# Second layer's expert mix as products with diagonal matrices on TensorE, and 56 of 64 normalisations on ScalarE by scale and bias, each engine's order rewritten

## The chip, the cores and the metric

One Trainium2 chip, one of its cores. The time is the device time of one execution in microseconds (us), the median of the runs shown. A core has five engines that run their own instruction streams in order and meet through semaphores: TensorE (PE, its weight loads apart as PEld), VectorE (DVE), ScalarE (ACT), GpSimd (POOL) and SyncE (SP, which here only issues DMAs).

## The reference, cut to what matters

```
for layer in (0, 1):                       # x is (4, 512, 128) float32
    xn = (x - mean(x)) / sqrt(var(x) + 1e-5)        # over the last axis
    x  = x + cross_attention(xn, ctx, bias, mask)   # 16 heads of 8, 77 keys
    xn = (x - mean(x)) / sqrt(var(x) + 1e-5)
    x  = x + experts(xn)
# layer 0: router, top 2 of 8 experts with capacity, expert = gelu(x wi) wo
# layer 1: gates, top 2 of 10 (8 true), then
combine_w = ...                                     # (tokens, 8), mostly zeros
expert_out = einsum('td,edh->teh', x, expert_w) + expert_b
out = einsum('te,teh->th', combine_w, expert_out)   # all 8 experts, weighted
```

## The kernel before, in words

The four batches of 512 tokens go through each layer in turn: eight *runs*, 0 to 3 in layer 0 and 4 to 7 in layer 1 (run 4 + b is batch b). A run is an attention part and an experts part, each on NT = 4 tiles of 128 tokens.

**Attention of a run.** `a_stats` (DVE) takes mean and variance, `a_rstd` (POOL, L395 and L399) the inverse deviation, `a_norm` (DVE, L1605) writes `a_xn`, one instruction for a tile; TensorE turns it (L1033), ScalarE copies it out (L662), TensorE makes the queries (L1039). Then for each tile: scores on TensorE (L1061, L1065), bias and row maximum on DVE (L1657, L1659), the maximum taken off on POOL (`shift`, L445), exp on ScalarE (L675), the probabilities turned on TensorE (L1080), copied by ScalarE (L683), weighed with the values on TensorE (L1099), `invert` and `normalise` on DVE (L1664, L1669), the projection (L1105), `add_residual` on DVE (L1676).

**Experts of a run.** `f_stats`, `f_rstd`, `f_norm` (again L1605, into `f_xn`) and the turn (L1121) make the normalised `f_xT`. A chain of some twenty small DVE instructions then chooses the experts (L1717 to L1803 and L1823 to L1850); in layer 0 its `oh` (L1769) is awaited by TensorE's `positions` (L1151). Layer 0 goes on with dispatch, `up`, gelu (L700), `down` and a gather through memory. In layer 1 all eight experts are computed for every tile by two products of 128x512 (L1251), experts 0 to 3 into the PSUM bank HBK and 4 to 7 into EBK. DVE weighs the first four, one `scalar_tensor_tensor` each that also adds to `acc` (`weigh_expert`, L1887), ScalarE weighs the other four (`scale_experts`, L725) and POOL adds these three times (`sum_experts`, L478 to L483). A product into a bank waits until DVE or ScalarE is done with the tile before. `acc` starts as the bias product plus x (`start_acc`, L1868). The last run has a bank for every product.

**What sets the order.** Nothing is scheduled at run time. For each engine the functions of all runs stand in one hand-set list at the end of its block, and each waits on semaphores only, so an instruction that waits holds up all that stands behind it on its engine. The runs overlap: while run 4 is in its attention, run 3 is in its experts. All of layer 0's experts are issued on TensorE before `expert_bias(4)` (L1225), with which the second layer's experts begin.

## Time and profile before

| | |
|---|---|
| median of 3 runs | 368.87 us (365.4 to 370.41) |
| the profiled execution | 371.24 us, of which 369.5 us from first to last instruction (span) |
| busy: PE, DVE, POOL, ACT | 301.3, 288.1, 200.7, 182.2 us |
| mean granted clock of TensorE | 0.919 of full speed |

The times of single instructions below come from the one profiled execution; the span is what they add up to, and 1.74 us lie outside it. An engine's idle time is put down in brackets to the instruction that ended it. The granted clock is 1 where TensorE runs at its upper level of 2.4 GHz, 0.5 at the lower of 1.2 GHz; a value between is a stretch with both.

### The profile page before, as it was taken

The numbers are of one execution on the slowest core, as the hardware profiler recorded it, in microseconds if no ns is written. First come the engines' busy times: TensorE is split into PE (matmuls) and PEld (weight loads), VectorE is DVE, ScalarE is ACT, GpSimd is POOL, SyncE is SP. The second block draws the span as 40 slices with busy tenths as digits, with TensorE's granted clock in tenths as the row PEclk, the third lists the DMA queues.
The fourth block names the chain that finished last, engine by engine and source line by source line (L and its number), as shares of the span: only waits on it lengthen the run. The fifth ranks groups of instructions, "written<-read, shape, count | busy, mean of one in ns | idle before, by whom it ended". The sixth has DMA issues, their size and how long they took to land.

```text
span 369.5 us, 8707 instructions
## 1 busy us (share of the span) xinstructions
PE 301.3 (82%) x3436; PEld 222.0 (60%) x3441; DVE 288.1 (78%) x659; ACT 182.2 (49%) x343; POOL 200.7 (54%) x218
## 2 busy tenths in 40 slices
PE   3697878999978996879897797996888788978870
PEld 2295656758857685768676676884535554653420
DVE  4479879979897478977979869568799999987561
ACT  3133523446945574917664627774364525641431
POOL 6264447824633465806782605778298717733515
PEclk9858999999998999989989879997899899988985
DMA  7993588233205100000100000121100000000000
GB/s 185 248 357 86 160 231 213 50 98 90 60 9 174 44 23 22 31 16 16 45 16 14 16 16 3 38 66 30 29 15 3 2 30 0 2 29 2 0 28 31
DMA packets 29756, 23.34 MB, mean 63 GB/s; under 512 B 2741, under 2 KB 27155, under 8 KB 29715
## 3 DMA queue, kind: packets, MB, share of 16 engines
q1 hardware_dynamic: 28691, 20.68, 19.7%
q0 software_dynamic: 1024, 2.10, 2.2%
q8 instruction: 27, 0.44, 0.5%
q14 instruction: 14, 0.11, 0.1%
HBM read 19.63 MB, written 3.15 MB: 62 GB/s over the span
## 4 chain that ended last, share of the span: by engine, by line
DVE 39%; issue 19%; PE 18%; POOL 15%; SPq 4%; ACT 3%; DMA 2%; POOLq 0%; DVEq 0%; ACTq 0%
DVE SC L1657 7%; POOL shared L496 6%; PE PB L1099 5%; POOL SC L445 5%; DVE mx L1659 4%; DVE acc L1887 3%; DVE rc L1664 3%; DVE a_xn L1605 3%; DVE f_xn L1605 3%; PE SP L1080 2%; SPq L234 2%; PE HBK L1251 2%; ACT PT L683 1%; PE EBK L1200 1%; DVE X L1855 1%
## 5 line engine op out<-in xcount | busy, mean ns | idle before, releaser
L445 POOL TENSOR_TENSOR SC<-SC,mx 128x1232 f32<-128x1232 f32 x32 | 72.0, 2250 | 91.3 <-DVE mx L1659 91.2
L683 ACT COPY PT<-SP 128x512 f32<-128x512 f32 (+1 forms) x96 | 44.1, 525 | 31.6 <-PE SP L1080 25.3
L1080 PE MATMUL SP<-ident,SC 128*128 128x128 f32 x320 | 45.2, 289 | 9.3 <-ACT SC L675 4.9
L675 ACT ACTIVATE SC<-SC 128x1232 f32<-128x1232 f32 x32 | 39.4, 1233 | 26.5 <-POOL SC L445 26.2
L1080 PEld LDWEIGHTS SP<-ident,SC 128*128 128x128 f32 x320 | 38.5, 150 | 17.0 <-ACT SC L675 8.3
L1659 DVE TENSOR_REDUCE mx<-SC 128x16 f32<-128x1232 f32 x32 | 46.0, 1436 | 1.1
L496 POOL DMA_INDIRECT shared<-slab,rows x32 | 32.8, 1024 | 16.2 <-issue 8.6
L1664 DVE RECIPROCAL rc<-PB 128x128 f32<-128x128 f32 x32 | 30.3, 947 | 9.6 <-PE PB L1099 9.6
L1186 PE MATMUL HBK<-ein,wi_s 128*128 128x128 f32 x256 | 35.9, 284 | 0.0
L1099 PE MATMUL PB<-PT,VB 128*32 128x128 f32 x768 | 31.1, 301 | 4.9 <-DVE X L1676 2.7
L1061 PE MATMUL SP<-KB,qT 32*128 32x308 f32 x256 | 28.5, 493 | 7.5 <-ACT PT L683 3.9
L1186 PEld LDWEIGHTS HBK<-ein,wi_s 128*128 128x128 f32 x256 | 31.7, 194 | 3.3 <-issue 1.6
L1200 PE MATMUL EBK<-wo_s,hT 128*64 128x128 f32 x512 | 33.2, 285 | 0.0
L1200 PEld LDWEIGHTS EBK<-wo_s,hT 128*64 128x64 f32 x512 | 29.3, 143 | 3.1 <-issue 1.7
L1099 PE MATMUL PB<-PT,rowmask 128*32 128x128 f32 x768 | 30.7, 299 | 0.0
L1657 DVE TENSOR_TENSOR SC<-SP,BI 128x1232 f32<-128x1232 f32 x16 | 22.8, 1427 | 8.8 <-PE SP L1065 8.7
L1657 DVE TENSOR_TENSOR SC<-SP,amp 128x1232 f32<-128x1232 f32 x16 | 22.9, 1430 | 8.4 <-PE SP L1061 8.4
L1099 PEld LDWEIGHTS PB<-PT,VB 128*32 128x32 f32 x768 | 21.4, 119 | 12.1 <-DVE X L1676 5.7
L700 ACT ACTIVATE hT<-HBK 128x512 f32<-128x512 f32 x32 | 19.1, 596 | 18.2 <-PE HBK L1186 18.0
L1099 PEld LDWEIGHTS PB<-PT,rowmask 128*32 128x32 f32 x768 | 24.7, 122 | 0.4
L725 ACT ACTIVATE weighed<-EBK,cw 128x128 f32<-128x128 f32 x52 | 14.8, 368 | 18.6 <-PE EBK L1251 15.1
L1605 DVE TENSOR_SCALAR f_xn<-X,f_mv,f_rs 128x128 f32<-128x128 f32 x32 | 18.1, 625 | 5.5 <-POOL f_rs L399 5.4
(188 smaller groups left out, 564.9 us busy)
## 6 DMA issues: line engine op xcount, KB each, us to landing
BI<-in_fside_Bx16xSxS SPq DMA_DIRECT2D x8, 1232.0 KB, 6.9
wi_s<-in_L_ffn_wi SPq DMA_DIRECT2D x1, 2048.0 KB, 9.0
slab<-W SPq DMA_DIRECT2D x16, 128.0 KB, 1.7
X<-in_x SPq DMA_DIRECT2D x4, 256.0 KB, 4.0
out<-acc SPq DMA_DIRECT2D x3, 256.0 KB, 2.1
MI<-in_mask_BxSxS_ik SPq DMA_DIRECT2D x8, 77.0 KB, 6.0
ew_s<-in_L_ffn_expert_w SPq DMA_DIRECT2D x1, 512.0 KB, 4.3
shared<-slab,rows POOLq DMA_INDIRECT x32, 2.6
```

Source lines behind the costliest of these rows:

```text
L445: g.tensor_tensor(S4, S4, m4, ALU.subtract).then_inc(s["shifted"], 1)
L496: g.indirect_dma_start(out=G[:, i, k, :], out_offset=None, in_=slab, in_offset=bass.IndirectOffsetOnAxis(ap=rows[:, i, k:k + 1], axis=0), ...
L675: sc.activation(S3, S3, ACT.Exp).then_inc(s["probs"], 1)
L683: sc.copy(PT[:, c0:c1, :].rearrange("p c t -> p (c t)"), SP[:, n, 0:(c1 - c0) * P]).then_inc(s["PTs"], 1)
L1080: last = te.transpose(SP[:, n, (c - c0) * P:(c - c0 + 1) * P], SC[i % 2][:, c * P:(c + 1) * P], ident[:])
L1099: last = te.matmul(PB[32 * q:32 * (q + 1), m * P:(m + 1) * P], w, PT[:, c, :], start=(k == mine[0]), stop=(k == mine[-1]))
L1186: last = te.matmul(HBK[:, c * P:(c + 1) * P], wi_s[:, e, c * P:(c + 1) * P], ein[:, e].rearrange("p g c -> p (g c)"), start=True, stop=True)
L1200: last = te.matmul(EBK[q * CAP:(q + 1) * CAP, g * D:(g + 1) * D], hT[(2 * k + q) % 4][:, c, g, :], wo_s[:, 2 * k + q, c, :], start=(c == 0 ...
L1605: v.tensor_scalar(xn[:, i, :], x_of(run, layer)[:, i, :], mv[:, i, 0:1], rs[:, i:i + 1], ALU.subtract, ALU.mult).then_inc(s[pre + "_xnok"], 1)
L1657: v.tensor_tensor(o, i0, i1, ALU.add).then_inc(s["added"], 1)
L1659: v.tensor_reduce(mx[i % 2][:].rearrange("p (u h) -> p u h", u=2), heads_of(S_), AX.X, ALU.max)\
L1664: v.reciprocal(rc[:], PB[:, P:2 * P]).then_inc(s["recips"], 1)
```

## The change

Three things change; what is computed stays.

**Normalisations.** 14 of the 16 calls (56 of 64 instructions) go from DVE to ScalarE, as Identity with scale 1/sd and bias -mean/sd. POOL has two more small instructions in each of the 16 `rstd` calls to make that bias. `a_norm(0)` and `f_norm(7)` stay on DVE.

**Expert mix of runs 4 to 6.** POOL writes for each tile eight diagonal matrices with the weights (`spread_weights`, two instructions of 128x512). Both halves of the experts go through the one bank HBK, and ScalarE copies each half to SBUF unscaled (`copy_experts`). TensorE multiplies each of the eight diagonals with its expert's 128x128 output and adds the product in EBK, on top of the bias that is already there (`mix`). DVE adds x once for a run (`finish`). `weigh_expert`, `start_acc`, `scale_experts` and `sum_experts` remain for run 7 alone.

**Order.** All five lists are rewritten. On SyncE the load of the last bias tile now stands behind the four stores of run 0's experts.

```
-                return HBK[:], EBK[:]
+                return HBK[:], HBK[:]
...
-            def rstd(aggr, mv, ve, rs, okv, okr, run):
+            def rstd(aggr, mv, ve, rs, nm, nb, okv, okr, run):
...
+                g.tensor_scalar(nm[:], mv[:, :, 0], -1.0, None, ALU.mult)
                 g.tensor_scalar(ve[:], mv[:, :, 1], EPS, None, ALU.add).then_inc(s[okv], 1)
...
                 g.tensor_tensor(rs[:], ve[:], half[:], ALU.pow).then_inc(s[okr], 1)
+                pool.wait_ge(s[okr], 2 * run + 1)
+                g.tensor_tensor(nb[:], nm[:], rs[:], ALU.mult).then_inc(s[okr], 1)
...
+            def spread_weights(f, i):
+                t = NT * batch_of(f) + i
+                pool.wait_ge(s["n_route"], ROUTE1 * (batch_of(f) + 1))
+                if t >= 2:
+                    pool.wait_ge(s["n_mix"], t - 1)
+                for n in range(2):
+                    e0, e1 = NE // 2 * n, NE // 2 * (n + 1)
+                    g.tensor_tensor(DG[i % 2][:, e0:e1, :], ident[:].unsqueeze(1).broadcast_to([P, NE // 2, P]),
+                                    cw[:, i, e0:e1].unsqueeze(2).broadcast_to([P, NE // 2, P]),
+                                    ALU.mult).then_inc(s["n_diag"], 1)
...
+            def scaled_norm(pre, rs, nb, xn, run):
...
+                act.wait_ge(s[pre + "_rstd"], 2 * run + 2)
+                x_in = sl(X, batch_of(run)).rearrange("p o i d -> p (o i) d")
+                for i in range(NT):
+                    sc.activation(xn[:, i, :], x_in[:, i, :], ACT.Identity, bias=nb[:, i:i + 1],
+                                  scale=rs[:, i:i + 1]).then_inc(s[pre + "_xnok"], 1)
...
+            def copy_experts(f, i, n):
+                t = NT * batch_of(f) + i
+                act.wait_ge(s["n_eo"], 2 * t + n + 1)
+                if n == 0 and t >= 2:
+                    act.wait_ge(s["n_mix"], t - 1)
+                sc.copy(Y[i % 2][:, NE // 2 * n:NE // 2 * (n + 1), :].rearrange("p e d -> p (e d)"), HBK[:])\
+                    .then_inc(s["n_copied"], 1)
...
             def experts(f, i):
...
-                            pe.wait_ge(s[("n_used", "n_scaled")[n]], NT * m + i)
...
+                            pe.wait_ge(s["n_copied"], t)
...
+            def mix(f, i):
+                t = NT * batch_of(f) + i
+                if i == 0:
+                    pe.wait_ge(s["n_bias"], batch_of(f) + 1)
+                pe.wait_ge(s["n_copied"], 2 * t + 2)
+                pe.wait_ge(s["n_diag"], 2 * t + 2)
+                for e in range(NE):
+                    last = te.matmul(EBK[:, i * D:(i + 1) * D], DG[i % 2][:, e, :], Y[i % 2][:, e, :],
+                                     start=False, stop=(e == NE - 1), skip_group_check=True)
+                last.then_inc(s["n_mix"], 1)
...
+            def finish(f):
+                m = batch_of(f)
+                dve.wait_ge(s["n_mix"], NT * (m + 1))
+                if m > 0:
+                    dve.wait_ge(s["st_out"], 16 * m)
+                v.tensor_tensor(acc[:].rearrange("p i d -> p (i d)"), EBK[:],
+                                sl(X, m).rearrange("p o i d -> p (o i) d"), ALU.add).then_inc(s["n_out"], 1)
...
             kept_inverse(7)
+            finish(6)
             weights(7)
             weigh_expert(7, 0, 0)
```

Three places of the order. TensorE, from the bias product of run 4 on (L1225 and L1230 turn the weights and multiply the bias, L1251 are the experts of one tile, the rest is attention of run 6). Before:

```order
L1225 MATMUL EBK<-ident,cw 32x128
L1230 MATMUL EBK<-eb_s,cwT 128x512
L1061 MATMUL SP<-KB,qT 128x308 x4
L1251 MATMUL HBK<-ew_s,f_xT 128x512
L1251 MATMUL EBK<-ew_s,f_xT 128x512
L1080 MATMUL SP<-ident,SC 128x128 x10
L1105 MATMUL PB<-WT,oT 128x128
L1251 MATMUL HBK<-ew_s,f_xT 128x512
L1251 MATMUL EBK<-ew_s,f_xT 128x512
```

and with the change (L1342 are the experts, L1354 the mix):

```order
L1317 MATMUL EBK<-ident,cw 32x128
L1322 MATMUL EBK<-eb_s,cwT 128x512
L1155 MATMUL SP<-KB,qT 128x308 x4
L1199 MATMUL PB<-WT,oT 128x128
L1342 MATMUL HBK<-ew_s,f_xT 128x512 x2
L1155 MATMUL SP<-KB,qT 128x308 x4
L1342 MATMUL HBK<-ew_s,f_xT 128x512 x2
L1354 MATMUL EBK<-Y,DG 128x128 x8
L1342 MATMUL HBK<-ew_s,f_xT 128x512 x2
L1174 MATMUL SP<-ident,SC 128x128 x10
L1354 MATMUL EBK<-Y,DG 128x128 x8
```

The two halves of a tile stand next to each other in all twelve pairs, now on one bank, with nothing of another part between them; a mix follows one or more pairs later.

VectorE in the choice of experts of run 2, before:

```order
L1754 TENSOR_TENSOR r_q<-r_p,r_m 128x4x8
L1605 TENSOR_SCALAR a_xn<-X,a_mv,a_rs 128x128 x4
L1760 TENSOR_TENSOR r_k<-r_q,rank 128x4x8
L1765 TENSOR_REDUCE r_s<-r_k 128x4
L1769 TENSOR_TENSOR oh<-r_k,r_s 128x4x8
```

and with the change:

```order
L1871 TENSOR_TENSOR r_q<-r_p,r_m 128x4x8
L1781 RECIPROCAL rc<-PB 128x128
L1877 TENSOR_TENSOR r_k<-r_q,rank 128x4x8
L1882 TENSOR_REDUCE r_s<-r_k 128x4
L1886 TENSOR_TENSOR oh<-r_k,r_s 128x4x8
```

The normalisation of run 4 is gone from between the small instructions; an `invert` stands there.

ScalarE around the copies of run 5's experts, with the change (L783 are the copies, L735 exp, L743 the copies of turned probabilities, L723 a normalisation, L710 the copy of the turned `f_xn`):

```order
L783 COPY Y<-HBK 128x512 x2
L735 ACTIVATE SC<-SC 128x2x616
L783 COPY Y<-HBK 128x512 x2
L743 COPY PT<-SP 128x512 x2
L743 COPY PT<-SP 128x256
L723 ACTIVATE f_xn<-X,f_nb,f_rs 128x128 x4
L735 ACTIVATE SC<-SC 128x2x616
L743 COPY PT<-SP 128x512 x2
L743 COPY PT<-SP 128x256
L783 COPY Y<-HBK 128x512 x2
L735 ACTIVATE SC<-SC 128x2x616
L783 COPY Y<-HBK 128x512
```

A copy of experts that comes due while ScalarE stands at an exp or a normalisation waits for it. Over the whole list, exp and gelu change places less often: ScalarE loads an activation table 25 times before and 19 times with the change.

## Rows read from the trace of the kernel before

**Rows 1.** The page, busy time of each engine, its share of the span.

```profile
PE 301.3 (82%) x3436; PEld 222.0 (60%) x3441; DVE 288.1 (78%) x659; ACT 182.2 (49%) x343; POOL 200.7 (54%) x218
```

**Rows 2.** Windows: length, busy of PE, PEld, DVE, ACT, POOL; clock; DMA share; GB/s.

```profile
20.00:266.30 246.30, 211.95 (x2736) 171.54 (x2740) 196.64 (x402) 134.92 (x220) 134.10 (x119) 0.93 0.25 71
266.30:354.60 88.30, 73.84 (x653) 43.15 (x649) 77.89 (x213) 38.88 (x98) 50.07 (x59) 0.94 0.04 12
354.60:369.50 14.90, 4.62 (x7) 1.19 (x7) 5.10 (x17) 4.46 (x17) 6.52 (x12) 0.59 0.06 19
```

**Rows 3.** Waits of PE from 20 to 266.3 us: us in total, times, longest.

```profile
PE EBK L1151 <- DVE oh L1769: 8.7, 4, 3.7
PE PB L1105 <- DVE oT L1669: 5.0, 3, 2.5
PE SP L1080 <- DVE SC L1657: 4.4, 4, 1.8
PE SP L1080 <- ACT SC L675: 4.3, 3, 2.0
PE MB L1121 <- DVE f_xn L1605: 3.9, 3, 2.1
```

**Rows 4.** Timeline, PE: first and last of the eight stalls behind a normalisation.

```profile
32.89 2.32 PE L1080 MATMUL SP<-ident,SC 128*128 128x128 f32 x10 [1.77 <-DVE SC L1657]
...
256.08 0.80 PE L1105 MATMUL PB<-WT,oT 128*128 128x128 f32 x2 [2.50 <-DVE oT L1669]
```

**Rows 5.** Timeline at 155 to 159 us: start, length, engine, instruction.

```profile
155.33 2.25 POOL L445 TENSOR_TENSOR SC<-SC,mx 128x1232 f32<-128x1232 f32 x1
155.34 3.08 DVE L1605 TENSOR_SCALAR a_xn<-X,a_mv,a_rs 128x128 f32<-128x128 f32 x4
...
159.03 0.18 PE L1151 MATMUL EBK<-oh,incl 128*128 128x16 bf16 x1 [3.70 <-DVE oh L1769]
```

**Rows 6.** Line L1605: durations in ns, min/median/max, first and last start.

```profile
L1605 DVE TENSOR_SCALAR f_xn<-X,f_mv,f_rs x32: 332/344/2271, 60.1 to 339.3; 128x128 f32<-128x128 f32 x32
```

**Rows 7.** Windows of line L1605 alone: length, DVE busy, clock, DMA.

```profile
20.00:266.30 246.30, 28.03 (x44) 0.93 0.25 71
266.30:354.60 88.30, 9.07 (x16) 0.94 0.04 12
```

**Rows 8.** Costliest groups: busy us, mean ns of one, idle before and its releaser.

```profile
L1887 DVE SCALAR_TENSOR_TENSOR acc<-HBK,cw,acc 128x128 f32<-128x128 f32 x51 | 17.5, 343 | 5.2 <-PE HBK L1251 4.3
L714 ACT ACTIVATE shared<-shared,gate 128x128 f32<-128x128 f32 x32 | 10.2, 395 | 1.8 <-DMA shared<-slab,rows 1.8
L683 ACT COPY PT<-SP 128x512 f32<-128x512 f32 x64 | 34.6, 592 | 29.4 <-PE SP L1080 23.1 <-PE PB L1099 6.2
L503 POOL TENSOR_TENSOR shared<-shared 128x512 f32<-128x512 f32 x4 | 5.1, 1264 | 2.0 <-ACT shared L714 1.9
L1868 DVE TENSOR_TENSOR acc<-EBK,X 128x512 f32<-128x512 f32 x3 | 2.0, 670 | 0.4 <-PE EBK L1230 0.4
L675 ACT ACT_TABLE_LOAD x8 | 10.3, 1283 | 0.1
```

**Rows 9.** Timeline, PE: four products of 128x128 in f32, and what followed.

```profile
128.15 1.05 PE L1186 MATMUL HBK<-ein,wi_s 128*128 128x128 f32 x8
129.13 0.86 PE L1099 MATMUL PB<-PT,VB 128*32 128x128 f32 x24
```

**Rows 10.** Timeline: a copy by ScalarE between two instructions of PE.

```profile
266.58 0.26 ACT L731 COPY cwT<-EBK 32x128 f32<-32x128 f32 x1 [2.64 <-PE EBK L1225]
...
266.98 0.66 PE L1230 MATMUL EBK<-eb_s,cwT 32*128 32x512 f32 x1 [0.44 <-ACT cwT L731]
```

**Rows 11.** Waits of PE from 266.3 to 354.6 us: us in total, times, longest.

```profile
PE HBK L1251 <- DVE acc L1887: 3.5, 5, 1.1
PE HBK L1251 <- DVE acc L1868: 1.5, 3, 0.8
```

**Rows 12.** The page, DMA issues: times, KB each, us from issue to landing.

```profile
out<-acc SPq DMA_DIRECT2D x3, 256.0 KB, 2.1
```

More of the change, by code:

```diff
@@ L171, in bass_xattn_moe_twice @@
         weighed = [sb(f"weighed{n}", [P, 2, 2, D])[:] for n in range(2)]
+        Y = [sb(f"Y{n}", [P, NE, D]) for n in range(2)]
+        DG = [sb(f"DG{n}", [P, NE, P]) for n in range(2)]
         pairs = sb("pairs", [P, 2, D])[:]
@@ L308, in store @@
             def store(b):
-                sp.wait_ge(s["n_done"], NT * (b + 1))
+                sp.wait_ge(s["n_out"], b + 1)
                 sp.dma_start(out_v[bass.ds(b, 1)].rearrange("o p g r d -> (o p) g r d"),
                              acc[:].rearrange("p (g r) d -> p g r d", g=2)).then_inc(s["st_out"], 16)
-            for b in range(B):
-                for k in range(NE // 2):
-                    keep(run_of(0, b), k)
-            for b in range(B - 1):
-                store(b)
+            load_mask(2, 0)
+            load_bias(2, 0)
+            load_mask(2, 1)
+            load_bias(2, 1)
+            load_mask(3, 0)
+            load_bias(3, 0)
+            load_mask(3, 1)
+            keep(0, 0)
+            keep(0, 1)
+            keep(0, 2)
+            keep(0, 3)
+            load_bias(3, 1)
+            keep(1, 0)
+            keep(1, 1)
+            keep(1, 2)
+            keep(1, 3)
+            keep(2, 0)
+            keep(2, 1)
+            keep(2, 2)
+            keep(2, 3)
+            keep(3, 0)
+            keep(3, 1)
+            keep(3, 2)
+            keep(3, 3)
+            store(0)
+            store(1)
+            store(2)
             for g in range(2):
-                sp.wait_ge(s["n_done"], NT * (B - 1) + 2 * (g + 1))
+                sp.wait_ge(s["n_done"], 2 * (g + 1))
                 sp.dma_start(out_v[B - 1, :, g], acc[:, 2 * g:2 * g + 2, :]).then_inc(s["st_out"], 16)
@@ L1353, in _ @@
             turn(2, 3, 1)
+            positions(1)
+            up(0, 7)
+            project(2, 2, 0)
+            query(3, 0)
+            down(0, 3)
+            dispatch(1, 0)
             dispatch(1, 1)
-            project(2, 2, 0)
             attn_scores(3, 0, 0)
@@ L1501, in _ @@
             expert_bias(5)
+            experts(5, 0)
+            project(6, 3, 1)
             attn_scores(7, 1, 1)
-            experts(5, 0)
             experts(5, 1)
@@ L1506, in _ @@
             turn(7, 0, 1)
-            project(6, 3, 1)
+            mix(5, 0)
             attn_scores(7, 2, 1)
             weigh_values(7, 0)
+            mix(5, 1)
+            f_xTr(6)
             turn(7, 1, 0)
@@ L1584, in statistics @@
             def statistics(pre, st, mv, run, layer, i0, i1):
+                if run > 0 and i0 == 0:
+                    dve.wait_ge(s[pre + "_aggr"], NT * run)
                 for i in range(i0, i1):
@@ L2016, in _ @@
             f_stats(2, 0, 3, 4)
-            f_norm(2, 0)
+            within(1)
+            softmax_max(3, 1, 0)
             softmax_max(3, 2, 0)
+            invert(3, 0)
+            normalise(3, 0)
+            of_expert(1)
             row(1)
-            add_mixture(0)
-            a_stats(4, 1)
             gates(1)
@@ L2037, in _ @@
             is_best(2, 1)
-            a_norm(4, 1)
+            invert(3, 1)
             ranked(2, 1)
@@ L2142, in _ @@
             first_best(4, 1)
+            invert(5, 2)
+            normalise(5, 2)
             pick(4, 1)
@@ L2265, in _ @@
             is_best(6, 1)
-            invert(7, 2)
             ranked(6, 1)
-            normalise(7, 2)
             first_best(6, 1)
@@ L2276, in _ @@
             divisor(6)
+            finish(5)
             kept_inverse(6)
             weights(6)
+            invert(7, 2)
+            normalise(7, 2)
+            add_residual(7, 2, 1)
             f_stats(7, 1, 0, 3)
```

811 lines of the change are left out of this document (388 added, 423 removed).

## The prediction, made before the changed kernel ran

> **What bounds the kernel now.** I read the page's busy times first: TensorE 301.3 us of a span of 369.5, VectorE 288.1, GpSimd 200.7, ScalarE 182.2 [rows 1]. Two engines carry the kernel, so work that moves from one to the other is not free. Next the windows, cut where the change cuts the program: at 266.3 us TensorE begins the second layer's experts, at 354.6 us it begins the bias product of the last run. Up to 266.3 us (the long stage) TensorE is busy for 211.95 of 246.30 us and VectorE for 196.64. From there to 354.6 us (the mix stage) VectorE is busy for 77.89 of 88.30 us, 88%, and TensorE for 73.84; in the last 14.90 us neither is full [rows 2]. Then the waits of TensorE: in the long stage four groups that VectorE ended make 8.7 + 5.0 + 4.4 + 3.9 = 22.0 us of its 34.4 us of idle time, and exp on ScalarE ended 4.3 us [rows 3]. In the mix stage its waits for the accumulation into `acc` come to 3.5 + 1.5 = 5.0 us of 14.5 us [rows 11]. So TensorE is the longest engine, and what it waits for is mostly VectorE. The clock comes last: its mean is 0.93 and 0.94 in the two stages [rows 2], so part of TensorE's busy time is run at the lower of its two levels.
>
> **What the change takes away.** A normalisation takes 344 ns at the median and 2271 ns at the most [rows 6]. The timeline shows where the long ones come from: at 155.33 us GpSimd begins a `shift` of 2.25 us, at 155.34 VectorE begins four normalisations that take 3.08 us together, and TensorE, whose `positions` need the `oh` behind them, stands for 3.70 us [rows 5]. Of TensorE's stalls over 0.6 us in the long stage eight end at a normalisation or at an instruction close behind one on VectorE: 1.77, 1.21, 2.06, 0.83, 3.70, 1.03, 1.23 and 2.50 us, in sum 14.3 us [rows 4, 5]. All normalisations of that stage hold VectorE for 28.03 us and those of the mix stage for 9.07 us, of which the last call stays [rows 7]. The 48 weighings that leave are 48 x 0.343 = 16.5 us of VectorE [rows 8]; the three `start_acc` become three `finish` of the same form.
>
> **Long stage.** Its TensorE work is the same on both sides. (a) The eight stalls go: -14.3 us. (b) The other waits of the four groups are 22.0 - 14.3 = 7.7 us. VectorE falls from 197 to 169 us of work in this stage, and I take half of them: -3.8. (c) With a mean clock of 0.93, 7% of 246 us, or 17 us, is what full speed would save at most [rows 2]. If the low stretches go with the stalls that precede them, half of that goes; I take less, -5, since only some of the stalls are long. (d) ScalarE loads its tables six times less, 6 x 1.28 = 7.7 us of ScalarE [rows 8]; TensorE waited 4.3 us for exp [rows 3], and I take half of that, -2. (e) The new way of a normalisation: two more small instructions on GpSimd and four on ScalarE of about 0.395 us, by the scaling with a scale from memory [rows 8], instead of four of 0.344. Fourteen calls are 56 x 0.395 = 22 us of ScalarE, which has room (134.9 of 246.3 us busy [rows 2]). On the path they count where TensorE waits for the normalised tile itself: +3. Sum: -22.1 us. The ends are -12 (only stalls that are a single long block go) and -34 (all 28 us of VectorE's time are path, plus c and d less e).
>
> For (d) the Trainium skill would have more. By its page "ScalarE: Activation LUTs", section "What ACT_TABLE_LOAD costs", every switch also drains the engine, about 2.66 us in all, so six switches would free 16 us of ScalarE and (d) would be nearer to -4 us. The trace speaks against that here: the eight loads ahead of exp took 1283 ns each with 0.1 us of idle time before all of them together [rows 8].
>
> **Mix stage.** (f) 96 products of 128x128 in f32. Four of that form take 0.98 us from start to start of the next group, 0.245 us each [rows 9]: +23.5 us on TensorE, beside nothing, since TensorE runs them in order. (g) Both halves of a tile's experts now use one bank, and the second may only start when ScalarE has copied the first. The copy is 0.592 us by a copy of that shape [rows 8]; around a copy of 0.26 us TensorE stood for 0.44 us [rows 10], so the hand-over is 0.18 us and a stall 0.77 us. Twelve pairs stand with nothing between their halves: +9.2 us. (h) The 5.0 us of waits for `acc` go [rows 11]. (i) TensorE's other idle time in the stage is 88.3 - 73.8 - 5.0 = 9.5 us. VectorE's work falls from 77.9 to about 77.9 - 16.5 - 7.7 = 54 us while the stage gets longer, so VectorE will be ready before TensorE nearly always; I take -7.5. (j) The clock of 0.94 [rows 2] leaves 5.3 us; a denser TensorE gets most of it, -4. Sum: +16.2 us. The ends are +11 (all idle time and all low clock gone) and +25 (half of i, none of j).
>
> GpSimd gets 24 products of 128x512 at 1.26 us (30 us) for 36 small sums; it was busy for 50.1 of 88.3 us there, so this hides [rows 2, 8]. If it didn't, it would delay `shift` and `mix`. On SyncE one load, the last bias tile, moves behind four stores of run 0; it is needed a whole run later, so nothing is charged.
>
> **Tail.** A new wait: `finish(6)`, 0.67 us, stands ahead of `weights(7)` on VectorE, and the store it releases must land, 2.1 us, before the last run may write `acc` [rows 8, 12]. The four first weighings have some two microseconds of slack before the bias product is ready, so +1.2 us stays of 0.67 + 2.1; the ends are +0.7 and +2.8.
>
> **Sum.** -22.1 + 16.2 + 1.2 = -4.7 us against the profiled execution's 371.24 us, which is 2.4 us above the median of the runs. Against the median: 368.87 - 4.7 = 364.2 us. I call a difference under 2%, 7.4 us, no change here; it is about what a measurement of this kernel can tell.
>
> **Rivals.**
> R1, clearly faster: all of VectorE's time in normalisations was path. For it: VectorE's share of 88% in the mix stage and 80% in the long one. Against it: TensorE was busy for 86% of the long stage, so 34 us of idle time is all that there is to take. Long stage -34.4, the rest as above: 368.87 - 34.4 + 16.2 + 1.2 = 351.9 us; with half of that extra gain, 358.
>
> R2, slower: the copies of the experts come late. ScalarE runs them in order between exps, normalisations and copies of probabilities; where two copies of probabilities, 2 x 0.592 us [rows 8], are ahead of a copy, a pair stalls for 1.95 us instead of 0.77. If each of the twelve does, +14.2 us: 364.2 + 14.2 = 378.4 us. The mechanism decides from a stall of 0.77 + 4.7/12 = 1.16 us on average: above that the kernel is slower than before. For it: the list has exps close to the copies in runs 4 and 5. Against it: most pairs have their two copies side by side, and run 6 has all eight in a row.
>
> R3, no gain from the long stage: the eight stalls only change their names, since an `invert` or a `shift` stands where the normalisation stood, and (a) to (c) give half. 364.2 + 11.5 = 375.7 us, no change or just beyond.
>
> R4, the shared port. VectorE's normalisation lasts long only beside a running GpSimd instruction [rows 5, 6], and 24 new ones of 1.26 us run in the mix stage. If each holds a small instruction of VectorE for half its length, that is 15 us of VectorE; with 54 us of work in over 100 it is hidden except in the chain of the last run's choice, some +3 us: 367 us. The Trainium skill, page "SBUF — State Buffer", section "SBUF: two separate sides", says that VectorE and GpSimd lock a port pair against each other for whole instructions, for VectorE instructions with two SBUF inputs too. By that rule moving the normalisations away does not end the blocking, since the small instructions of the choice have two SBUF inputs, and the new products add to it.
>
> **Numbers.** Forecast as summed, 0.42; R1 0.24; R2 0.13; R3 0.15; R4 0.06. The forecast's own range, from its ends in the long stage of -27 to -17 and in the mix stage of +13 to +21, is 356 to 373 us. Range for 8 in 10: 352 to 379 us. Faster by over 2% (below 361.5 us): nearly all of R1 and 0.12 of the forecast, 0.36. Slower by over 2% (above 376.2 us): R2 and 0.05 of R3 and 0.02 of the forecast, 0.20. The rest, 0.44, is within 2%.
>
> **What would show it.** Long stage: `expert_bias(4)` starts at about 244 us instead of 266.3; the waits for `oh` and `f_xn` fall below half; VectorE's busy time falls to about 237 us in all. TensorE's busy time rises to about 320 us. Mix stage: about 104 us long, twelve waits of the expert product for a copy, 0.7 to 0.9 us each; over 1.2 us each would be R2. VectorE there at about half of the time. In the tail a wait of the first weighing for the store. The forecast is wrong if the long stage keeps 255 us or more up to `expert_bias(4)`, or if TensorE's idle share in the mix stage stays above 15%.

## The result and the profile after

The changed kernel takes 353.77 us (median of 10 runs, 352.39 to 354.62), the kernel before in the same session 368.56 us (365.4 to 371.01). The ratio is 0.9612 with a 95% interval of 0.9573 to 0.9651: 14.8 us were won, where 4.7 were forecast. The time lies inside the range, at its lower end and next to rival R1's 351.9; the forecast itself, no change by 2%, was wrong.

The page of the changed kernel (span 352.6 us), busy time of each engine:

```profile
PE 301.2 (85%) x3629; PEld 226.9 (64%) x3633; DVE 238.5 (68%) x555; ACT 194.4 (55%) x369; POOL 215.7 (61%) x238
```

Against [rows 1] TensorE is busy for as long as before, with 193 instructions more; VectorE has lost 49.6 us. The chain of work that ended last, by engine, in the page of the kernel before and in this one:

```profile
DVE 39%; issue 19%; PE 18%; POOL 15%; SPq 4%; ACT 3%; DMA 2%; POOLq 0%; DVEq 0%; ACTq 0%
PE 31%; POOL 24%; issue 16%; DVE 13%; ACT 12%; DMA 3%; POOLq 0%; DVEq 0%; ACTq 0%
```

Before, VectorE holds the longest part of that chain; now TensorE does. The windows, cut at the same places of the program (length, busy PE, PEld, DVE, ACT, POOL, clock, DMA share, GB/s):

```profile
20.00:234.40 214.40, 194.62 (x2709) 155.98 (x2712) 162.75 (x353) 141.48 (x258) 138.29 (x139) 1.00 0.28 80
234.40:337.80 103.40, 91.35 (x854) 62.78 (x850) 59.94 (x156) 44.98 (x89) 59.68 (x59) 0.98 0.03 10
337.80:352.60 14.80, 3.55 (x8) 0.89 (x6) 5.10 (x17) 3.77 (x15) 6.52 (x12) 0.72 0.10 36
```

Set beside [rows 2] this gives the result by stages:

| stage | before | after | difference | forecast |
|---|---|---|---|---|
| long, TensorE idle | 34.35 | 19.78 | -14.6 | -17.1 (terms a, b, d, e) |
| long, TensorE busy | 211.95 | 194.62 | -17.3 | -5 (term c) |
| mix | 88.30 | 103.40 | +15.1 | +16.2 |
| tail | 14.90 | 14.80 | -0.1 | +1.2 |

The rows add up to the 16.9 us between the two spans, and not to the 14.8 us between the medians, because the profiled execution of the kernel before, 371.24 us, was a slow one and that of the changed kernel, 354.34 us, a fast one. The clock of 0.93 is not owed to that: `mix_only`, `before_filled` and `load8_before` below, with the old order, have it in their long stages too.

The miss stands in one row. The work of TensorE in the long stage is the same on both sides, and it took 17.3 us less time; its clock there is 1.00 instead of 0.93. Whether that is a cause or a companion is what most of the experiments are about.

Waits of TensorE in the long stage, the five largest (us in total, times, longest):

```profile
PE HBK L1280 <- ACT hT L760: 4.6, 6, 1.5
PE SP L1155 <- ACT PT L743: 3.5, 6, 1.5
PE SP L1174 <- ACT SC L735: 3.4, 3, 1.4
PE PB L1193 <- ACT PT L743: 1.6, 3, 0.7
PE SP L1174 <- DVE SC L1774: 1.0, 3, 0.5
```

In [rows 3] four of five groups end on VectorE, the longest single wait is 3.7 us; now ScalarE ends nearly all, and none is over 1.5 us. And in the mix stage, with the costliest new groups (busy us, mean ns | idle before and its releaser):

```profile
PE HBK L1342 <- ACT Y L783: 9.2, 13, 1.2
...
L509 POOL TENSOR_TENSOR DG<-ident,cw 128x512 f32<-128x512 f32 x24 | 24.8, 1058 | 17.3 <-DVE cw L1967 15.9 <-PE EBK L1354 1.4
L783 ACT COPY Y<-HBK 128x512 f32<-128x512 f32 x24 | 14.0, 583 | 27.6 <-PE HBK L1342 27.4
```

The waits for the copies are 9.2 us, the same as in term (g), though in thirteen waits and not in twelve.

### The profile page after: what moved, and what is told of

Its sections match the earlier page's. It is cut to its first block, busy times and chain, and to the rows that moved or that the text cites. A ratio compares the mean times of both kernels' runs of the same rounds, so it can differ in the third digit from the quotient of the medians.

```text
span 352.6 us, 9046 instructions
## 1 busy us (share of the span) xinstructions
PE 301.2 (85%) x3629; PEld 226.9 (64%) x3633; DVE 238.5 (68%) x555; ACT 194.4 (55%) x369; POOL 215.7 (61%) x238
## 4 chain that ended last, share of the span: by engine, by line
PE 31%; POOL 24%; issue 16%; DVE 13%; ACT 12%; DMA 3%; POOLq 0%; DVEq 0%; ACTq 0%
POOL shared L536 7%; POOL SC L474 6%; PE HBK L1342 5%; PE EBK L1354 5%; PE SP L1174 5%; PE PB L1193 4%; DVE SC L1774 2%; POOL DG L509 2%; ACT SC L735 2%; PE SP L1155 2%; ACT PT L743 2%; DVE mx L1776 2%; PE HBK L1280 2%; DMA shared<-slab,rows 2%; DVE Dm L1933 1%
## 5 line engine op out<-in xcount | busy, mean ns | idle before, releaser
L735 ACT ACTIVATE SC<-SC 128x1232 f32<-128x1232 f32 x32 | 39.5, 1237 | 30.6 <-POOL SC L474 30.4
L743 ACT COPY PT<-SP 128x512 f32<-128x512 f32 (+1 forms) x96 | 43.4, 524 | 10.0 <-PE SP L1174 9.6
L1174 PE MATMUL SP<-ident,SC 128*128 128x128 f32 x320 | 42.1, 278 | 4.5 <-ACT SC L735 3.4
L1174 PEld LDWEIGHTS SP<-ident,SC 128*128 128x128 f32 x320 | 36.3, 144 | 9.8 <-ACT SC L735 5.5
L1774 DVE TENSOR_TENSOR SC<-SP,amp 128x1232 f32<-128x1232 f32 x16 | 23.0, 1436 | 22.1 <-PE SP L1155 22.1
L509 POOL TENSOR_TENSOR DG<-ident,cw 128x512 f32<-128x512 f32 x24 | 24.8, 1058 | 17.3 <-DVE cw L1967 15.9
L1342 PE MATMUL HBK<-ew_s,f_xT 128*128 128x512 f32 x50 | 27.4, 630 | 9.2 <-ACT Y L783 9.2
L1294 PE MATMUL EBK<-wo_s,hT 128*64 128x128 f32 x512 | 31.5, 276 | 1.0 <-ACT W L767 1.0
L1155 PE MATMUL SP<-KB,qT 32*128 32x308 f32 x256 | 26.5, 471 | 6.4 <-ACT PT L743 3.5
L1193 PE MATMUL PB<-PT,VB 128*32 128x128 f32 x768 | 27.9, 278 | 3.4 <-DVE X L1793 1.7
L1774 DVE TENSOR_TENSOR SC<-SP,BI 128x1232 f32<-128x1232 f32 x16 | 23.0, 1437 | 10.4 <-PE SP L1159 10.1
L783 ACT COPY Y<-HBK 128x512 f32<-128x512 f32 x24 | 14.0, 583 | 27.6 <-PE HBK L1342 27.4
L1193 PEld LDWEIGHTS PB<-PT,VB 128*32 128x32 f32 x768 | 19.2, 109 | 14.7 <-DVE X L1793 8.2
L1193 PE MATMUL PB<-PT,rowmask 128*32 128x128 f32 x768 | 27.6, 277 | 0.0
L760 ACT ACTIVATE hT<-HBK 128x512 f32<-128x512 f32 x32 | 19.0, 593 | 15.1 <-PE HBK L1280 14.7
```

The costliest lines, as they stand in the source:

```text
L735: sc.activation(S3, S3, ACT.Exp).then_inc(s["probs"], 1)
L743: sc.copy(PT[:, c0:c1, :].rearrange("p c t -> p (c t)"), SP[:, n, 0:(c1 - c0) * P]).then_inc(s["PTs"], 1)
L1155: last = te.matmul(SP[:, r4, 0:HQ * J], qT[rows, i * P:(i + 1) * P], KB[rows, batch_of(a) + B * layer].rearrange("p h j -> p (h j)"), star ...
L1174: last = te.transpose(SP[:, n, (c - c0) * P:(c - c0 + 1) * P], SC[i % 2][:, c * P:(c + 1) * P], ident[:])
L1193: last = te.matmul(PB[32 * q:32 * (q + 1), m * P:(m + 1) * P], w, PT[:, c, :], start=(k == mine[0]), stop=(k == mine[-1]))
L1294: last = te.matmul(EBK[q * CAP:(q + 1) * CAP, g * D:(g + 1) * D], hT[(2 * k + q) % 4][:, c, g, :], wo_s[:, 2 * k + q, c, :], start=(c == 0 ...
```

## The experiments

All are timed against the kernel before, in the same session. A profile is of one execution, so its stages need not add up to the medians. In the profiles the start of `expert_bias(4)` marks the end of the long stage (266.3 us before, 234.4 after).

### The normalisations alone, and the order alone

`norm_only` is the kernel before with only this:

```
+            def scaled_norm(pre, rs, nb, xn, run):     # on ScalarE, its bias by GpSimd, as in the change
...
-            a_norm(1)          # fourteen such calls out of VectorE's list
+            a_scaled(1)        # fourteen into ScalarE's, the order of all else kept
```

> Kernel before, with nothing but the 14 normalisation calls moved to ScalarE; every list otherwise in the old order, the mix still on VectorE, ScalarE and GpSimd. PATH theory (VectorE's time in normalisations is path wherever it stands, and the low clock goes with the stalls behind it): expert_bias(4) starts about 30 us earlier than 266 us, the mix stage loses some 5 us, total 332 to 340 us, and TensorE's busy time falls by over 15 us at a clock above 0.97. ORDER theory (the gain came from the lists): 360 to 367 us, the waits for oh and for the turned probabilities stay, and the clock stays below 0.95.

Measured: 361.89 us, ratio 0.9788 [0.9701, 0.9876], inside what theory ORDER said. Windows of its long and mix stage:

```profile
20.00:256.10 236.10, 208.27 (x2737) 166.25 (x2741) 174.57 (x358) 151.21 (x264) 139.07 (x141) 0.97 0.26 73
256.10:344.30 88.20, 72.28 (x654) 41.87 (x649) 71.71 (x201) 43.43 (x110) 51.77 (x67) 0.96 0.04 12
```

VectorE has lost 22.1 us of work in the long stage, and the stage only 10.2: 6.5 us of TensorE's idle time and 3.7 of its busy time. The waits behind normalisations partly changed their names, and the clock is 0.97, where theory ORDER had it under 0.95:

```profile
PE EBK L1194 <- DVE oh L1814: 6.5, 4, 2.5
PE SP L1123 <- ACT SC L704: 6.0, 6, 1.8
PE SP L1123 <- DVE SC L1702: 2.9, 3, 1.1
```

That is rival R3's mechanism in part: `oh` is still waited for 6.5 us (8.7 before), exp 6.0 (4.3 before). The trace shows how. The normalisations that left had held VectorE for 28.03 us [rows 7], and its work fell by 22.1 only, since other instructions now stood beside GpSimd. The longest wait for `oh`, 2.53 us, comes where the 3.70 us of [rows 5] were, and there a small instruction of the choice lasts as long as GpSimd's `shift` (151.21 to 153.45 us):

```profile
151.33 2.17 DVE L1805 TENSOR_TENSOR r_k<-r_q,rank 128x32 f32<-128x32 f32 x1
```

The eight instructions of this form in the long stage take 0.50 us on average before, 0.81 in `norm_only`, and 0.24 in the changed kernel.

`hybrid` takes the lists of the changed kernel up to `expert_bias(4)`, and behind it the lists and the expert mix of the kernel before, with the normalisations on ScalarE:

```
 PE  list: changed kernel's up to expert_bias(4),   then the rest of the old one
 ACT list: changed kernel's up to copy_cwT(4),      then the rest of the old one
 DVE list: changed kernel's up to weights(4),       then the rest of the old one
 POOL list: changed kernel's up to gather(3, 2),    then the rest of the old one
```

> The new order up to the bias product of run 4, then the old order; normalisations on ScalarE, the mix as before on VectorE, ScalarE and GpSimd with two banks. If the stages add up as the trace of the changed kernel says, the long stage is 234 us, the mix stage 80 to 88 us (88.3 before, less the normalisations), the tail 15 us: 330 to 338 us, faster than the changed kernel by some 15 us, and the mix on TensorE was a loss that the normalisations paid for. If the mix stage was bound by VectorE and must have the mix on TensorE to be fed earlier, it is 95 us or more and the total 345 us or more.

Measured: 343.26 us, ratio 0.9321 [0.926, 0.9381], faster than the changed kernel by 10 us, and between the two cases of the expectation.

```profile
20.00:234.30 214.30, 194.62 (x2709) 156.04 (x2712) 162.69 (x356) 141.58 (x258) 139.40 (x139) 1.00 0.28 80
234.30:325.00 90.70, 75.31 (x662) 42.99 (x658) 73.09 (x202) 43.48 (x110) 54.96 (x71) 0.92 0.05 14
```

Its long stage is the changed kernel's, to 0.1 us. Between `norm_only` and `hybrid` only the order differs up to there, and it is worth 256.1 - 234.3 = 21.8 us; the normalisations in the old order are worth 10.2. Of the 32 us of the long stage two thirds are the order, on top of the moved normalisations; the medians of the whole kernels (0.9788 and 0.9321) say the same. VectorE's work in the stage falls with the order from 174.57 to 162.69 us; two instructions that now come later are 2.9 us of that, and the rest is the same instructions taking less time. And the old mix in 90.7 us against 103.4 shows that the mix on TensorE, with its order, is a loss of 12.7 us behind the same long stage.

`norm8_dve_b` was to show the new order with the normalisations on VectorE: eight of the fourteen calls back there. In the new order the statistics of the next run stand ahead of them, so these calls use the wrong run's mean and deviation; only the time is read.

> The changed kernel with 8 of the 14 calls (a 1 to 4, f 0 to 3, all in the long stage) back on VectorE in the new order. Moving the 14 calls alone in the old order brought expert_bias(4) from 266.3 to 256.1 us, and the new order with them to 234.3. PATH theory: the 32 instructions of 0.64 us are 20 us of VectorE and come back whole, with low clock behind new stalls: expert_bias(4) at 250 to 258 us, total 370 to 378 us. ORDER theory (the lists alone made the 22 us): expert_bias(4) at 235 to 242 us, total 354 to 362 us. Normalisations that start beside a shift on GpSimd should take about 2.2 us, the others 0.34.

Measured: 399.44 us, ratio 1.0876 [1.0801, 1.0952]. Both theories missed, and it decides nothing: TensorE waited for `f_xn` 23.6 us, 7.9 at the longest, so the calls stood at poor places of VectorE's list. A form with all fourteen calls on VectorE, `norm8_dve`, gave no time, as its lists wait for each other in a circle. What the new order is worth without the move to ScalarE is thus not shown.

### The mix in the old order

`mix_only` has the old lists, the old normalisations and the mix on TensorE, its functions put in by hand; `both_old` adds the normalisations on ScalarE.

```
             experts(4, 0)
+            mix(4, 0)          # and so on, with copy_experts, spread_weights, finish
```

> Old order, normalisations on VectorE, the mix of runs 4 to 6 on TensorE with one bank and copies by ScalarE. The long stage stays at 266 us. The mix stage gets 23.5 us of products and 9 us of stalls for copies less 5 us of waits and some idle time: 88 + 16 to 88 + 25 us. Total 385 to 394 us: slower. If VectorE was what bound the mix stage, the 16.5 us taken from it pay and the total is 366 to 374 us.

> Both moves in the old order: normalisations on ScalarE, mix on TensorE placed by hand. If the stages add up: long stage 256 us as with the normalisations alone, mix stage somewhat under the 122 us that the mix alone had in the old order, as VectorE has less to do there, tail 15: 385 to 393 us, slower than before. If the two moves help each other, under 375 us.

Measured: 407.85 us, ratio 1.1087 [1.1017, 1.1157], and 396.29 us, 1.0815 [1.0728, 1.0901]. Both are slower than their expectations. Their mix stages take 122.2 and 120.8 us. In `mix_only` TensorE waits in it:

```profile
PE HBK L1310 <- ACT Y L765: 11.8, 14, 2.4
PE EBK L1322 <- POOL DG L491: 7.7, 3, 3.0
```

The products wait for diagonals that GpSimd, busy in order with `shift`, has not written; the changed kernel has no such wait. My estimate of +16.2 us for the mix is thus one for an order fitted to it. What a mere edit costs is twice that: +34 us (122.2 against 88.3).

### What bounds the mix stage

`split` puts other work of TensorE between the two halves of each of the twelve pairs (the expectation says eleven), to cover the copy; `split_tail` besides gives the last run its own accumulator, so that its first weighing waits for no store.

```
-            experts(5, 0)
-            project(6, 3, 1)
+            experts(5, 0, (0,))
+            project(6, 3, 1)
+            experts(5, 0, (1,))
```

> The changed kernel with other work of TensorE's list (a mix, a turn, a projection) put between the two halves of eleven of the twelve pairs. The waits of the expert products for the copies, 9.2 us, should fall to 1 to 3 us; if they are path, the total falls by 4 to 8 us to 346 to 350 us; if ScalarE or the scores then end the waits instead, it stays within 2 us.

> As split, and the last run has its own acc, so that it waits for no store, with finish(6) moved behind the first three weighings. The wait of 2.12 us for the store goes; finish's 0.68 us and part of the wait were path by the forecast (+1.2 us): 1 to 1.5 us below split. The first weighing follows the expert product at once.

Measured: 352.54 us, 0.9613 [0.9541, 0.9684], and 354.21 us, 0.9646 [0.9564, 0.9728]. Waits for the copies fell from 9.2 to this:

```profile
PE HBK L1342 <- ACT Y L783: 3.8, 7, 1.1
```

and the mix stage of the profile from 103.4 to 101.0 us; but `split_tail`, with the same 3.8 us of waits, has 103.1, and the median gained nothing that can be told from zero. The tail store that `split_tail` takes away cost nothing either.

`mix1` leaves seven of each mix's eight products out (seven experts' part is missing from runs 4 to 6); `mix16` does each product twice (that part is doubled).

```
-                for e in range(NE):
+                for e in range(1):            # mix1
+                for e in range(2 * NE):       # mix16, with DG[.., e // 2] and Y[.., e // 2]
```

> The changed kernel with only the first of the eight products of each mix, so that seven experts are left out of the sum: 84 products less. If products are path one for one, 84 x 0.245 = 20.6 us less in the mix stage: 333 us in all, the stage 83 us. If VectorE, GpSimd or the copies bound the stage as soon as TensorE has room, 8 to 15 us less: 339 to 346 us.

> The changed kernel with each of the 96 products of the mixing done twice (the experts' part of the sum is doubled by it). Removing 84 of them moved nothing: in mix1 TensorE's busy time in the mix stage fell by 11.1 us and not by 20.6, since its clock fell, and its waits grew by 10.8. Theory TENSORE BOUND FROM ABOVE (the products are the path of the stage as it is, another chain only just beneath): 96 x 0.245 = 23.5 us less a few that fall into the waits, so 371 to 378 us. Theory OTHER CHAIN (something else sets the stage, products are hidden): under 360 us.

Measured: `mix1` 354.39 us, 0.9649 [0.9543, 0.9755]; `mix16` 371.97 us, 1.0113 [1.0076, 1.015]. Windows of the mix stage, `mix1` first, then `mix16`:

```profile
234.70:337.90 103.20, 80.30 (x686) 46.84 (x682) 61.02 (x156) 45.49 (x90) 60.17 (x60) 0.93 0.04 13
```

```profile
234.00:356.30 122.30, 112.74 (x1046) 83.54 (x1042) 59.44 (x158) 45.26 (x90) 61.06 (x61) 0.99 0.03 11
```

96 products more cost 18.9 us of the stage, 21.4 us of TensorE's busy time less 2.5 of waits. (A product of the experts or of the mix makes two instructions in the trace, so their x2 is one product.) 84 products less gave nothing, though they are 84 x 0.245 = 20.6 us of TensorE by term (f), or 84 x 0.223 = 18.7 us by `mix16`'s busy time: its busy time fell only by 11.1, as the rest of its work ran at a lower clock, and its idle time grew from 12.1 to 22.9 us. At the end of the stage, `mix1`:

```profile
318.83 4.03 POOL L509 TENSOR_TENSOR DG<-ident,cw 128x512 f32<-128x512 f32 x4
...
323.00 0.33 PE L1215 MATMUL MB<-ident,f_xn 128*128 128x128 f32 x1 [0.67 <-DVE f_xn L1722]
...
324.87 2.07 PE L1342 MATMUL HBK<-ew_s,f_xT 128*128 128x512 f32 x2 [0.68 <-ACT Y L783]
...
332.11 5.09 PE L1342 MATMUL SP<-ew_s,f_xT 128*128 128x512 f32 x8
```

The rows show where the gain stayed. GpSimd begins the last run's `f_rstd` at 316.95 us, against 320.01 in the changed kernel, so 56 products less had brought that chain, the last run's attention through GpSimd, VectorE and ScalarE, forward by 3.1 us only. Then even this goes: the last `f_norm`, now beside four diagonals of GpSimd, takes 4.21 us instead of 2.73, the second half of a tile's experts takes 2.07 us where at full clock it takes 1.12, and four products of the last run 5.09 instead of 3.60. So TensorE and the chain are about equally long here. Term (f) is near as a price for adding (0.20 us a product in the stage, 0.22 of busy time, for 0.245), and worthless as a price for taking away: the order had filled the room beside that chain.

### The clock, and VectorE's room

`stall` puts a long instruction ahead of the last `oh` of each first-layer routing in the changed kernel:

```
+                if layer_of(f) == 0 and c == 1:
+                    v.reciprocal(dzo[f][:], dz[:])        # 128x600, 3.89 us
```

> The changed kernel, with one reciprocal of 128x600 on scratch (about 3.8 us) on VectorE ahead of the last oh in the routing of each of the four runs of layer 0. In the changed kernel TensorE waits for oh 0.2 us in all and its clock is 1.00 in the long stage. If the low clock follows long stalls, each run's positions wait 2 to 3.5 us and a stretch at the lower level follows: long stage 214.4 + 8 to 14 us of stalls + 4 to 8 us of low clock, mean clock of the stage about 0.95. If the clock has another cause, the stalls come back but the clock stays at 1.00 and the stage grows by no more than the stalls.

Measured: 373.5 us, ratio 1.0157 [1.0049, 1.0265], so +19.7 us for 15.6 us of VectorE in four places. The waits for `oh` come to 13.7 us (0.2 without it), and the windows (the long stage, and two of 5 us at and behind the first stall) show the rest:

```profile
20.00:254.50 234.50, 205.02 (x2707) 162.84 (x2711) 176.11 (x357) 141.82 (x258) 135.71 (x139) 0.94 0.26 73
70.00:75.00 5.00, 3.31 (x30) 2.94 (x34) 4.96 (x9) 1.45 (x3) 3.11 (x4) 0.50 0.00 0
75.00:80.00 5.00, 4.78 (x23) 2.05 (x19) 3.48 (x3) 0.00 (x0) 0.00 (x0) 0.50 0.00 0
```

TensorE's busy time is up by 10.4 us for the same work, more than the 4 to 8 us expected. Does the wait cause that? `stall_filled` keeps the four waits and gives TensorE products that nothing reads to do in them:

```
+                for _ in range((14, 9, 15, 11)[b]):
+                    te.matmul(EBK[:, 2 * P:3 * P], ident[:], ident[:], start=True, stop=True)
                 pe.wait_ge(s["m_route"], ROUTE0 * b + 16)
```

> The stall kernel (a reciprocal of 128x600 ahead of each first-layer routing's last one-hot) with 14, 9, 15 and 11 products of 128x128 that nothing reads, put on TensorE inside its four waits for that one-hot, each filling shorter than its wait. The waits stay for everything behind them; only TensorE is not idle in them. Theory CLOCK (a wait costs its length and, behind it, a stretch at the clock's lower level): the 10.4 us by which TensorE's busy time grew in stall's long stage comes back, so about 363 us (360 to 367), with the granted clock of the stage near 1.00. Theory WAITS ONLY (the busy time grew for another reason): no change, 372 to 375 us.

Measured: 365.81 us, ratio 0.993 [0.989, 0.997], 7.7 us less than `stall`. The same two windows:

```profile
70.00:75.00 5.00, 3.62 (x45) 2.75 (x44) 4.97 (x9) 1.35 (x3) 3.37 (x5) 1.00 0.00 0
75.00:80.00 5.00, 4.50 (x30) 2.26 (x27) 4.97 (x5) 0.00 (x0) 1.04 (x1) 1.00 0.01 3
```

More work on TensorE made the kernel faster: the idle stretch, not the work, had brought the lower level. In this order a stall of 3.4 us on average costs 4.9 us, and 1.9 of them come back when it is filled. The same fillers in the kernel before:

> The kernel before with 6, 14 and 9 such products inside its waits for the one-hot of the second, third and fourth run (1.70, 3.70 and 2.48 us); nothing else is changed. In its profile the clock fell behind these: 0.67 in 115 to 120 us, 0.73 in 160 to 165, 0.54 and 0.77 in 210 to 220. Theory CLOCK: these stretches come back at full clock, some 1.6 + 1.3 + 2.3 + 1.2 = 6 us, so a ratio of about 0.983, and no more, since the start (20 to 40 us), 185 and 255 stay low behind other waits. That would say that 6 of the 17 us of TensorE's busy time between before and after belong to three waits alone. Theory WAITS ONLY: 1.00.

Measured: 367.85 us, ratio 0.9995 [0.995, 1.0041]. A miss for my theory CLOCK. The stretches behind the filled waits did run at full clock, but others fell (windows of `before_filled`):

```profile
115.00:120.00 5.00, 5.00 (x108) 4.58 (x107) 4.28 (x10) 4.15 (x5) 1.66 (x3) 1.00 0.67 209
145.00:150.00 5.00, 5.00 (x68) 4.19 (x69) 4.79 (x16) 1.09 (x3) 0.34 (x2) 0.72 0.01 3
160.00:165.00 5.00, 5.00 (x110) 4.12 (x109) 4.42 (x9) 0.79 (x2) 0.00 (x0) 1.00 0.01 3
...
200.00:205.00 5.00, 5.00 (x62) 4.76 (x61) 3.40 (x7) 3.25 (x5) 2.31 (x2) 0.50 0.01 3
```

In the kernel before, 115 to 120 had 0.67, 160 to 165 had 0.73, and 200 to 205 had 1.00. Over the long stage the waits for `oh` fell from 8.7 to 0.9 us, and those for VectorE's `oT`, `SC` and `X` rose from 5.0, 4.4 and 1.6 to 5.5, 5.0 and 2.7. The mean clock of the stage stayed at 0.93, so this run tells that filling three waits gives nothing; full clock throughout it doesn't test. Single executions of the kernel before say more: in the same session one took 366.81 us at a mean clock of 0.913 and one 366.79 at 0.948. The executions of the changed kernel run from 354.62 us at 0.978 to 352.39 at 0.992. In the old order the slow stretches were mostly room beside VectorE. `hybrid_filled` puts 6 and 7 such products into two waits of the hybrid:

> The hybrid (the new order up to expert_bias(4), the mix as before) with 6 and 7 such products inside two waits of TensorE behind expert_bias(4), of 1.68 and 1.72 us, behind which the clock was 0.50 in 240 to 245 us. Theory CLOCK: 2.5 to 3 us less than the hybrid, so about 340.5 us. Theory WAITS ONLY: the hybrid's 343 us.

Measured: 342.72 us, 0.9284 [0.9215, 0.9353], beside 343.26 us and 0.9321 for the hybrid: not told apart, and not the 2.5 us of theory CLOCK. In its profile 240 to 245 us runs at full clock, and other stretches (250 to 270) are lower.

Then VectorE's side. `load` and `load8` put eleven groups of four and of eight instructions that nothing reads into the changed kernel's VectorE list, `load8_before` the same groups of eight into the kernel before's:

```
+            def load():
+                for k in range(8):
+                    v.tensor_scalar(dzo[k][:], ident[:], 1.5, 2.0, ALU.subtract, ALU.mult)
```

> The changed kernel, and on VectorE behind each a_stats of runs 1 to 6 and each f_stats of runs 0 to 4 four more instructions of the normalisation's form that read the identity and write scratch, so that VectorE carries the time of the 11 moved calls of the long stage again, with nothing waiting for them. PATH theory: 44 instructions of 0.34 us and up to 2 us beside a shift are about 28 us, and most of it comes back: expert_bias(4) at 255 us or later. ORDER theory (in the new order VectorE has room: 162.8 of 214.4 us busy): under 10 us come back, expert_bias(4) at 236 to 244 us, and the clock stays above 0.97.

> The changed kernel with eleven groups of eight tensor_scalar of 128x128 on VectorE that nothing reads or waits for, spread over its long stage behind the statistics (load had eleven groups of four, 5.0 us more of VectorE's busy time). So some 10 us more of VectorE's work. Theory ORDER (with the new order VectorE's time is no longer what the long stage ends by): 354 to 357 us, as load. Theory VECTORE (its time is the path in every order): 364 us.

> The kernel before with the same eleven groups of eight at the same places of its own VectorE order, some 10 us more of VectorE's work. In before_filled the clock behind three waits was given back and nothing was won, so something other than TensorE ended the old order's long stage. Theory OLD ORDER BOUND BY VECTORE: 7 to 10 us slower, a ratio of 1.019 to 1.027. Theory OLD ORDER BOUND BY TENSORE AND ITS CLOCK: under 1.01.

| | VectorE's work added | median | against its own kernel | ratio |
|---|---|---|---|---|
| load | 5.0 us | 355.57 | +1.8 us (by the ratios +3.9) | 0.9718 [0.9591, 0.9846] |
| load8 | 10.0 us | 362.4 | +8.6 us | 0.9838 [0.9782, 0.9894] |
| load8_before | 8.5 us | 377.21 | +9.7 us | 1.0226 [1.014, 1.0312] |

Each difference is to the median of the same kernel without the groups (353.77 and 367.54 us). In the kernel before, VectorE's 8.5 us cost about themselves (5 to 11 us by the interval; its profiled execution, 374.15 us, has 3.6 in the long stage), as theory OLD ORDER BOUND BY VECTORE said. In the new order the first 5 us cost 1.8 to 3.9 us (in the profile the long stage grew by 0.4), the next 5 all of themselves, with the clock again at 0.97:

```profile
20.00:244.30 224.30, 201.36 (x2712) 160.64 (x2712) 172.74 (x441) 141.84 (x258) 141.81 (x139) 0.97 0.27 77
```

`load8` is nearer to theory VECTORE (364 us) than to ORDER. The new order has a few us of room for VectorE, not a stage in which VectorE's time is no matter; and at 8 to 10 us the two orders answer so alike that this load alone doesn't tell them apart. That VectorE ended the old long stage rests on the load together with the chain by engine and the executions above.

## Why the prediction was wrong, point by point

**What bounds the kernel: right in half.** "TensorE is the longest engine, and what it waits for is mostly VectorE" holds of the profile. The step from there was not: I counted TensorE's idle and busy time as separate accounts. The chain by engine, `load8_before` and `before_filled` say that the old long stage ended mostly by VectorE, and that TensorE's slow stretches were largely room beside it.

**(c), the clock: the term that failed.** -5 was put and 17.3 us measured, and the bound of 17 us was in the text. I reasoned that "only some of the stalls are long". In the new order no wait is over 1.5 us, and each stretch of 5 us in the long stage runs at 1.00, so all of it came back. The mechanism, low stretches behind stalls, is shown by `stall` and `stall_filled`. But it was a gain only together with the order: filling three waits of the kernel before gave nothing, as the low stretches moved to other waits. That the order as such carries two thirds of the gain has no term of its own in my sum; I priced it by the stalls that it would remove, and the stalls pull the clock with them.

**(a), (b), (d) and (e), the waits: right in sum, wrong in cause.** -17.1 against -14.6 measured. The moved normalisations alone gave 6.5 us of it, and the order the other 8.0. So (a), "the eight stalls go: -14.3", is not what moving the normalisations does. In `norm_only` small instructions of the choice take their places beside `shift`, which is R3's mechanism; the new order takes most of that away, which no term had. R1's end, -34.4 for the long stage, is nearly what was measured (-31.9), but by another road than "all of VectorE's normalisation time": by TensorE's busy time as much as by its idle time. Its objection, that 34 us of idle time is all there is to take, was the same error of two accounts. (The end of -34 that I gave the stage by another sum, 28 + 5 + 2 - 3, is 32.)

**(d), the table loads.** `L735 ACT_TABLE_LOAD` is x8 at 1283 ns with 0.1 us idle before all, as in [rows 8], so no drain shows in the changed kernel either. Six table loads are gone, as said (25 to 19). The waits for exp fell from 4.3 to 3.4 us, -0.9 for my -2.

**(e), the new normalisation.** Priced at 395 ns a normalisation, by a form with a scale from memory. This one has scale and bias from memory:

```profile
L723 ACT ACTIVATE a_xn<-X,a_nb,a_rs x28: 478/482/506, 24.9 to 264.8; 128x128 f32<-128x128 f32 x28
```

It takes 482 ns, 87 more. The page "ScalarE: Activation LUTs" of the Trainium skill, section "What ACT_TABLE_LOAD costs", gives 186 ns + 0.833 ns an element and about 93 ns for each operand of [128,1]: 479 ns for this form, an estimate by the page, and the trace agrees. ScalarE hid the 5 us; TensorE waited 1.0 us for `f_xn`.

**Mix stage: +16.2 put, +15.1 measured.** TensorE's busy time rose by 17.5 us where (f) less (j) had 19.5, and a product costs 0.20 us of the stage when added (`mix16`), not 0.245. (g) has its 9.2 us of waits, (h) went, and (i) left 2.9 us of other idle time where 2.0 were put. But `mix1` and `split` show that these terms cannot be read back one by one: without them a second chain ends the stage at nearly the same time. A sum that comes out right is not a sum whose terms are right. GpSimd's products took 1.04 to 1.06 us, not 1.26, and hid as said, but only in the order fitted to them: `mix_only` has 7.7 us of waits for them.

**Tail: +1.2 put, none measured.** The wait is there, by this row of the changed kernel (the first weighing, 2.12 us behind the store), but `split_tail`, without it, gained nothing. That TensorE's own work, the bias product and the experts, takes as long is an argument and not a measurement.

```profile
339.19 0.35 DVE L2005 SCALAR_TENSOR_TENSOR acc<-HBK,cw,X 128x128 f32<-128x128 f32 x1 [2.12 <-DMA out<-acc]
```

**The signs.** `expert_bias(4)` was put at 244 us and came at 234.4; VectorE's 237 us are 238.5; the mix stage's 104 us are 103.4, its copy waits are 9.2 us; VectorE is busy for 58% of it, put at about half; TensorE's 320 us are 301.2, which is the failed term seen from the other side. Neither of my two signs of a wrong forecast came (255 us or more up to `expert_bias(4)`, an idle share above 15% in the mix stage; it is 12%): both looked to the slow side, and the miss was on the fast one. R2 did not happen: the waits for copies are 0.7 us on average, 1.2 at most. R4 shows in the chain of the last run: its `f_norm` on VectorE, beside two diagonals of GpSimd, takes 2.73 us for four tiles instead of 1.11, with single ones up to 1215 ns.

## What to carry to other kernels

Do not split a stage into idle time and busy time of its longest engine and price them apart: behind a wait the same work can run at half the clock, as behind `stall`'s, so a removed stall may give back more than itself, and where another engine ends the stage it may give nothing. Before pricing an edit of an order that is already fitted, load the suspected engine with work that nothing reads: what 5 and 10 us more do to the time says how much room it has. When instructions leave an engine, look at what now stands beside the other engine's long ones: here the hold passed from the normalisations to the small instructions behind them. And when a change has parts, run each alone: here two thirds of the long stage's gain was the order, and the mix on TensorE cost 10 us that nobody would have seen in the total.

## What the hardware showed

**TensorE did more and the kernel got faster.** Forty-nine products that nothing reads, put into four waits, took 7.7 us off (`stall` to `stall_filled`), the granted clock in 70 to 80 us going from 0.50 to 1.00, from its lower level to its upper.

**Small VectorE instructions are held by GpSimd, by their form.** In the changed kernel `oh` (L1886) and `r_q` (L1871), with two inputs in SBUF, have a median under 200 ns, and take up to five times that beside a running GpSimd instruction (in `norm_only` one took 2.17 us); the row maximum (L1867), with one input, between the same neighbours has its 0.17 us:

```profile
102.00 1.16 POOL L495 TENSOR_TENSOR xres<-f_xn,xh 128x512 f32<-128x512 f32 x1
102.21 0.99 DVE L1886 TENSOR_TENSOR oh<-r_k,r_s 128x32 bf16<-128x32 f32 x1
...
103.91 1.16 POOL L499 TENSOR_TENSOR xl<-xres,xm 128x512 bf16<-128x512 f32 x1
104.00 0.17 DVE L1867 TENSOR_REDUCE r_m<-r_p 128x4 f32<-128x32 f32 x1
...
104.21 0.92 DVE L1871 TENSOR_TENSOR r_q<-r_p,r_m 128x32 f32<-128x32 f32 x1
```

Both long ones end as the GpSimd instruction ends (103.20 for 103.16, 105.13 for 105.07). The page "SBUF — State Buffer" of the Trainium skill, section "SBUF: two separate sides", has this rule, an exclusive lock for the whole instruction between VectorE with two SBUF inputs and a GpSimd instruction that reads SBUF, and the trace agrees. The normalisations on ScalarE, 56 of them, run from 477 to 524 ns whatever GpSimd does.

**Left open.** What of the 21.8 us of the order belongs to which of its moves wasn't tried apart, nor the order without the moved normalisations. That less hold by GpSimd is a part of the order's gain is read from the traces; no run changes it alone.
